# Query and key parts of two attention layers stored head by head as neighbouring rows, and loaded 32 partitions at a time

## The diff under test

The columns of the query and key weights (and biases) are permuted on the host, so that in q_parts and k_parts the four heads of a unit at one head column r lie in neighbouring rows. For one r the four heads then form one stretch of DRAM, (j t), instead of four rows apart. Layer 0's 307 selected keys go to a tensor of their own with rows of 307, and its matmuls read `ks` with heads 307 elements apart. The six products are reordered so that two groups with neighbouring parts (or the same part, read twice) are loaded by one transfer into 32 partitions: six transfers for a unit instead of twelve, with the same bytes. The sums of products are the same.

```diff
-QPART = [0, 0, 1, 1, 0, 2]
-KPART = [0, 1, 0, 1, 2, 0]
+QPART = [(0, 1), (0, 0), (1, 2)]
+KPART = [(0, 1), (1, 2), (0, 0)]
...
+        ks_of = [ks[:].rearrange("p a h t -> p a (h t)")[:, :, 0:G4 * TOPK].rearrange("p a (h t) -> p a h t", h=G4), ks[:]]
...
+        kd0 = nc.dram_tensor("k_parts_selected", [3, B, D, TOPK], BF16, kind="Internal").ap()
...
-            def load(layer, u, a):
-
-                nk = TOPK if layer == 0 else S
-                for src, dst, sel_, w in ((qd, qs, QPART, S), (kd, ks, KPART, nk)):
-                    for r, part in enumerate(sel_):
-                        rows_ = src[part].rearrange("b (g j r) t -> (b g) r j t", g=G4, j=G4)
-                        sp.dma_start(dst[16 * r:16 * r + 16, a, :, 0:w],
-                                     rows_[u, :, :, 0:w])\
-                          .then_inc(qk_in[layer][a], 16)
...
+            def load_two(layer, u, r, src, dst, parts_):
+
+                both = src.rearrange("s b (g r j) t -> s (b g) r (j t)", g=G4, j=G4)[:, u]
+                first, second = parts_
+                if first == second:
+                    both = both[first:first + 1].broadcast_to([2, HD, both.shape[2]])
+                else:
+                    both = both[first:second + 1]
+                sp.dma_start(dst[32 * r:32 * r + 32, u % 3, 0:both.shape[2]], both).then_inc(qk_in[layer][u % 3], 16)
+
+            def load(layer, u):
+
+                for r in range(3):
+                    load_two(layer, u, r, qd, qs[:].rearrange("p a h t -> p a (h t)"), QPART[r])
+                    load_two(layer, u, r, (kd0, kd)[layer], ks[:].rearrange("p a h t -> p a (h t)"), KPART[r])
...
-            for r in range(6):
-                load_group(0, r)
+            load(1, 0)
             store_pieces(NPC0 + 9, 7, q1, NPC0)
-            for r in range(6):
-                load_group(1, r)
+            load(1, 1)
...
-                        pe.wait_ge(qk_in[of][a], 192 * (v // 3) + 192)
+                        pe.wait_ge(qk_in[of][a], 96 * (v // 3) + 96)
...
-                                       ks[0:QROWS, a, hd + j, k0:k0 + w], start=(j == 0),
+                                       ks_of[of][0:QROWS, a, hd + j, k0:k0 + w], start=(j == 0),
...
+    def head_rows(w):
+        return w.reshape(w.shape[:-1] + (G4, G4, HD)).swapaxes(-1, -2).reshape(w.shape)
...
-        "wq": A(L0_attn_wq).T, "wk": A(L0_attn_wk).T, "wv": A(L0_attn_wv).T, "wo": A(L0_attn_wo).T,
+        "wq": head_rows(A(L0_attn_wq).T), "wk": head_rows(A(L0_attn_wk).T), "wv": A(L0_attn_wv).T, "wo": A(L0_attn_wo).T,
```

More of the change, by code:

```diff
@@ L535, in first_loads @@
                 sp.wait_ge(dve_left, 1)
-                load(0, 0, 0)
-                load(0, 1, 1)
+                load(0, 0)
+                load(0, 1)
             def clear_rows(i):
@@ L560, in attention_dma @@
                     sp.wait_ge(p_free[layer], steps.plan.ne * (v - 2) + 2)
-                    load(layer, v, v % 3)
+                    load(layer, v)
                     mrow(v - 1)
@@ L568, in q0 @@
                 b, i = divmod(i, 6)
-                return (qd, b, i // 2, (i % 2) * QW, QW) if i < 4 else (kd, b, i - 4, 0, TOPK)
+                return (qd, b, i // 2, (i % 2) * QW, QW) if i < 4 else (kd0, b, i - 4, 0, TOPK)
             store_pieces(0, NPC0 // B, q0, 0)
@@ L1640, in scores @@
                         hd = 2 * pair + j
-                        mm = pe.matmul(ps[0:n, 2 * pair + j, 0:w], ks[0:QROWS + 1, a, hd, c * chunk:c * chunk + n],
+                        mm = pe.matmul(ps[0:n, 2 * pair + j, 0:w], ks_of[layer][0:QROWS + 1, a, hd, c * chunk:c * chunk + n],
                                        qs[0:QROWS + 1, a, hd, qh * QW + q0:qh * QW + q0 + w],
@@ L2035 @@
         "loraB": np.tile(np.pad(A(L0_tok_lora_B).T, ((32 - R, 0), (0, 0))), (TQ, 1)),
-        "wq": A(L0_attn_wq).T, "wk": A(L0_attn_wk).T, "wv": A(L0_attn_wv).T, "wo": A(L0_attn_wo).T,
+        "wq": head_rows(A(L0_attn_wq).T), "wk": head_rows(A(L0_attn_wk).T), "wv": A(L0_attn_wv).T, "wo": A(L0_attn_wo).T,
         "wi1": A(L0_attn_wi1).T, "wi2": A(L0_attn_wi2).T,
-        "bq": A(L0_attn_bq).reshape(KD, P).T, "bk": A(L0_attn_bk).reshape(KD, P).T,
+        "bq": head_rows(A(L0_attn_bq)).reshape(KD, P).T, "bk": head_rows(A(L0_attn_bk)).reshape(KD, P).T,
         "bv": A(L0_attn_bv), "bo": A(L0_attn_bo),
@@ L2047 @@
         "wq_lat": A(L1_attn_wq_lat), "wk_lat": A(L1_attn_wk_lat), "wv_lat": A(L1_attn_wv_lat),
-        "wq_heads": A(L1_attn_wq_heads), "wk_heads": A(L1_attn_wk_heads), "wv_heads": A(L1_attn_wv_heads),
+        "wq_heads": head_rows(A(L1_attn_wq_heads)), "wk_heads": head_rows(A(L1_attn_wk_heads)), "wv_heads": A(L1_attn_wv_heads),
         "w_proj": A(L1_attn_w_proj), "b_proj": A(L1_attn_b_proj),
```

## The program it belongs to

```python
Q = (x @ wq.T + bq).reshape(B, S, H, hd).transpose(0, 2, 1, 3)     # layer 0; K, V alike
scores = jnp.einsum('bhqd,bhkd->bhqk', Q, K) / math.sqrt(hd)
scores = jnp.where(sparse_mask[:, None, None, :] == 0, -jnp.inf, scores)
attn = jax.nn.softmax(scores, axis=-1)
...
q = x @ wq_lat @ wq_heads                                          # layer 1; k, v alike
att = jnp.einsum('bhqd,bhkd->bhqk', q, k) * SCALE                  # causal mask, softmax
```

## Where the time went without the edit

| | before |
|---|---|
| time, median of 3 runs (lowest to highest) | 1023.63 us (1016.79 to 1029.51) |
| the profiled execution's own time; its span | 1016.43 us; 1014.7 us |
| PE matmul, DVE, ACT, POOL busy | 81%, 66%, 50%, 37% of the span |
| chain that ended last: DMA `ks<-k_parts`; SyncE's issue at L517 | 3%; 2% of the span |
| loads of `ks` from k_parts, 48 of 38.4 KB (layer 0) and 48 of 128 KB (layer 1), issue to landing | 4.7 us; 7.6 us |
| loads of `arena` (qs) from q_parts, 96 of 128 KB | 5.3 us |
| L1680 matmul, 640 of them in both layers | 183.8 us busy, mean 337 ns |
| DMA rate in the slices from 761 to 939 us (the experts of layer 1) | 242 to 302 GB/s |

### One profiled run, no edit

How to read it: one execution, slowest core, us unless ns; L and a number is a source line. 1 busy time by engine, 2 the same in 40 slices (tenths; PEclk the granted TensorE clock), 3 DMA queues, 4 the chain that set the end, 5 groups by cost and what they waited for, 6 DMA issues and landing times.

```text
span 1014.7 us, 15887 instructions
## 1 busy us (share of the span) xinstructions
PE 824.3 (81%) x5248; PEld 483.8 (48%) x5248; DVE 666.4 (66%) x1615; ACT 505.2 (50%) x793; POOL 375.5 (37%) x437
## 2 busy tenths in 40 slices
PE   2779789999899777974699999999977499998800
PEld 1345233333476554632244444444534388988700
DVE  3895767777347778696988888888454533346523
ACT  2233166676644786351146666666654156665500
POOL 7677300000007545675122221222117773065065
PEclk9989689999979999997789999999979599999955
DMA  5106925232432343137647666685006799799553
GB/s 150 25 32 123 199 54 78 42 56 28 135 108 80 110 131 100 40 124 140 110 63 160 142 138 114 122 159 146 2 1 257 296 298 286 242 302 283 176 165 103
DMA packets 133216, 135.01 MB, mean 133 GB/s; under 512 B 13936, under 2 KB 116624, under 8 KB 131984
## 3 DMA queue, kind: packets, MB, share of 16 engines
q1 hardware_dynamic: 124032, 107.77, 42.5%
q0 software_dynamic: 9104, 26.23, 8.8%
HBM read 74.03 MB, written 65.82 MB: 138 GB/s over the span
## 4 chain that ended last, share of the span: by engine, by line
PE 53%; DVE 12%; POOL 12%; DMA 8%; issue 7%; ACT 4%; SPq 4%; DVEq 0%; POOLq 0%; ACTq 0%
PE ps L1658 10%; PE ps L1680 9%; PE ps L1641 8%; PE ps L1596 6%; PE ps L1607 5%; POOL sorted_x L814 4%; DMA ks<-k_parts 3%; POOL sorted_x L787 3%; POOL oN L870 3%; PE ps L1583 3%; SPq L517 2%; PE ps L1668 2%; PE ps L1714 2%; DVE mA L930 2%; PE ps L1685 1%
## 5 line engine op out<-in xcount | busy, mean ns | idle before, releaser
L1333 ACT ACTIVATE arena<-ps 128x1024 f32<-128x1024 f32 (+5 forms) x288 | 240.8, 881 | 162.3 <-PE ps L1641 161.0
L1680 PE MATMUL ps<-ks,arena 96*128 96x307 bf16 (+4 forms) x640 | 183.8, 337 | 28.8 <-DMA ks<-k_parts 19.3
L1641 PE MATMUL ps<-arena,ks 97*128 97x512 bf16 (+5 forms) x576 | 154.8, 354 | 5.1 <-DMA arena<-mT 4.9
L930 DVE TENSOR_REDUCE mA<-ps 128x1 f32<-128x512 f32 (+3 forms) x216 | 135.4, 666 | 29.1 <-PE ps L1685 20.2
L1658 PE MATMUL ps<-arena 128*32 128x512 f32 (+5 forms) x1152 | 135.0, 541 | 1.6 <-POOL arena L756 0.5
L1680 PEld LDWEIGHTS ps<-ks,arena 96*128 96x128 bf16 x640 | 57.6, 99 | 155.3 <-issue 48.0
L930 DVE TENSOR_REDUCE mbf<-ps 128x1 bf16<-128x307 f32 x256 | 103.5, 472 | 25.3 <-PE ps L1680 24.7
L1263 DVE COPY tail<-wbig 128x512 f32 x128 | 55.6, 435 | 82.4 <-issue 49.2
L870 POOL DMA_INDIRECT oN<-sorted_y,wk_sb x64 | 62.0, 969 | 95.8 <-DMA sorted_y<-tail 67.1
L754 POOL TENSOR_TENSOR post<-eps 128x1 f32<-128x1 f32 x64 | 12.4, 194 | 195.2 <-ACT arena L1333 195.2
L1596 PE MATMUL ps<-tail 128*128 128x128 f32 x512 | 69.7, 280 | 8.5 <-ACT tail L1532 5.0
(11 more groups left out here) (223 smaller groups left out, 1405.4 us busy)
## 6 DMA issues: line engine op xcount, KB each, us to landing
ks<-sorted_x SPq DMA_DIRECT2D x64, 256.0 KB, 3.9
sorted_y<-tail SPq DMA_DIRECT2D x64, 256.0 KB, 3.1
sorted_x<-wk_sb SPq DMA_DIRECT2D x10, 1280.0 KB, 9.1
arena<-q_parts SPq DMA_DIRECT2D x96, 128.0 KB, 5.3
wbig<-in_e_w SPq DMA_DIRECT2D x8, 1024.0 KB
q_parts<-arena SPq DMA_DIRECT2D x16, 384.0 KB, 3.0
ks<-k_parts SPq DMA_DIRECT2D x48, 128.0 KB, 7.6
sorted_x<-wk_sb SPq DMA_DIRECT2D x2, 1792.0 KB, 11.6
```

The source lines that it names most:

```text
L930: nc.vector.tensor_reduce(o, ps[:, bank, 0:per * w].rearrange("p (j k) -> p j k", j=per), AX.X, ALU.max).then_inc(free[bank], 1)
L1333: nc.scalar.activation(pT[0:n, g % 2, 2 * pair:2 * pair + 2, 0:w], ps[0:n, 2 * pair:2 * pair + 2, 0:w], ACT.Exp).then_inc(p_in[layer], 1)
L1641: mm = pe.matmul(ps[0:n, 2 * pair + j, 0:w], ks[0:QROWS + 1, a, hd, c * chunk:c * chunk + n], qs[0:QROWS + 1, a, hd, qh * QW + q0:qh * QW ...
L1680: mm = pe.matmul(ps[:, bank, j * w:(j + 1) * w], qs[0:QROWS, a, hd + j, qt * P:(qt + 1) * P], ks[0:QROWS, a, hd + j, k0:k0 + w], start=(j ...
```

## A guess before measuring

Where the change acts, the kernel was taken as mostly bound by its engines, with key loads 3% of the chain. Gains of 6.5 + 4.6 + 3.5 = 14.6 us from 1023.6 us gave 1009 us, range 999 to 1020 us.

## Timing with the edit

Slower: a run takes 23.8% more time than it did.

| | before | changed |
|---|---|---|
| time, median (lowest to highest) | 1022.02 us (1016.79 to 1029.51), 4 runs | 1261.18 us (1259.09 to 1266.06), 4 runs |
| ratio, 95% interval | | 1.238 (1.233 to 1.244) |
| the profiled execution's own time; its span | 1016.43; 1014.7 us | 1266.06; 1264.3 us |
| mean granted clock of TensorE | 0.916 | 0.826 |

The change makes the kernel 239 us slower. Lines of the changed kernel's page: the span and PE's busy time, the packets, the hardware queue (packets, MB, share of 16 engines), and the chain that ended last.

The account below looks back on a forecast made before the run.

Parts of the forecast that it names:

- Later units are loaded early enough, so half as many issues in them buy nothing.: Units after each layer's start: key loads hold 3% of the chain, only at layer starts, so no gain there.
- Rows of 8 KB instead of 2 KB: Layer 1's start, unit 0's keys: 200 to 280 GB/s instead of 144, landing 6 to 8 us earlier, taken as 6.5.
- The second wait of layer 1, 4.58 us: Layer 1's start: TensorE's wait for unit 1's keys should go altogether, counted as 4.6 us.
- At layer 0's start twelve issues instead of 24: Fewer issues before the last stores of pieces: ScalarE's 5.43 us wait and what follows move forward by 3.5 us.
- The other side: Layer 0's matmuls: odd head offsets make them a quarter slower, about 40 us, near 1049 us; slower by over 2% 0.05.
- 2.7 us saved in a unit's load: Layer 1's start, unit 0's load: six issues fewer end the issuing some 2.7 us earlier.

## Looking back

### Why the prediction was wrong

The forecast was 1009 us, 1.4% faster, for a change that brought 1261 us. The main cause: the paired load is written with the two parts as its outermost dimension (2 x 16 rows x 8 KB), and such a transfer runs on two of the 16 DMA engines. With nothing but loads in flight the DMA share was 0.13 and the rate 52 GB/s, and two packets were in flight at a time; the kernel before had a share of 1.09 and 154 GB/s in loads alone. With the 16 rows walked first and everything else kept, the share was 0.98, the rate 221 GB/s, 16 or more packets were in flight for most of the time, and the kernel took 1008.75 us instead of 1261.18 us.

The Trainium skill has this as a rule: by its page DMA: Bandwidth & Descriptors, section "Why a DMA increments its semaphore by 16 and not by 1", a transfer is given the largest number of engines, up to 16, that divides the slowest dimension of both sides. By it 2 and 32 make two engines, 16 and 32 make 16. The trace agrees: shares of 0.13 and 0.98, and 1,344 packets more on the queue with the rows first, 14 for each of 96 loads.

TensorE's waits for keys, together with its wait at the delayed start of layer 0, grew from 22.1 to 235.1 us, which is 213.0 of the 249.6 us between the two spans. Its busy time grew by 40.2 us as well, for the same 5,248 matmuls, at a mean granted clock of 0.826 instead of 0.916. How much of these 40 us stands on the path was not measured apart.

Step by step:

- "Later units are loaded early enough, so half as many issues in them buy nothing." This is the step that failed. It priced the issues and took it for granted that a transfer still goes over all 16 engines. Nor had the loads time in hand, as the prediction read them, with key loads on the chain only where each layer starts. In the kernel before, TensorE already waited for three later units of layer 0:

```profile
160.39 0.43 PE L1680 MATMUL ps<-ks,arena 96*128 96x307 bf16 x2 [0.53 <-DMA ks<-k_parts]
179.12 0.43 PE L1680 MATMUL ps<-ks,arena 96*128 96x307 bf16 x2 [0.30 <-DMA ks<-k_parts]
216.21 0.44 PE L1680 MATMUL ps<-ks,arena 96*128 96x307 bf16 x2 [0.27 <-DMA ks<-k_parts]
```

  Their landings are 12.7 of the 32.7 us that key loads held on the chain. In layer 1, unit 3's last data came at 560.60 us, 4.6 us before its first matmul. On two engines a unit of layer 0 came every 35.70 us instead of 18.72 (210.49 to 246.19, and 199.22 to 217.94, between rows of maxima), one of layer 1 every 46.84 instead of 29.81. The two attentions lost 187 us by it. With 16 engines the step holds: walked rows first, the two attentions' stages differ from before by +0.06 and -0.04 us.
- Rows of 8 KB instead of 2 KB should bring layer 1's first load nearer to 200 to 280 GB/s, with unit 0 landing 6.5 us earlier. In the change as it was made, TensorE's first wait of layer 1 grew from 13.64 to 30.97 us. With rows first the data were there 10.39 us after the first issue (460.75 to 471.14) instead of 15.67, 5.3 us earlier, near to the size named. But the reason was wrong: with 8 KB rows in twelve loads of 16 partitions the rate in loads alone was 150 GB/s, as before (154), the data were there after 14.60 us, and the time was 1020.51 us, no change (ratio 0.999, 0.995 to 1.003).
- The second wait of layer 1, 4.58 us, put down to unit 1's keys, should go altogether. It did not: in the changed kernel it was 22.18 us, and with the rows first, where unit 1's six loads were all issued by 489.9 us, their last data packet ended at 495.76 us and PE's record names no DMA, TensorE still stood for 4.62 us until 502.12 us. The rows-first kernel's lines of PE and of VectorE there, from two timelines:

```profile
497.19 0.31 PE L1685 MATMUL ps<-causal,identb 128*128 128x128 bf16 x1
502.12 0.58 PE L1680 MATMUL ps<-ks,arena 96*128 96x128 bf16 x4 [4.62 <-issue]
...
496.45 2.47 DVE L930 TENSOR_REDUCE mA<-ps 128x1 f32<-128x512 f32 x4
498.84 2.47 DVE L930 TENSOR_REDUCE mB<-ps 128x1 f32<-128x512 f32 x4
```

  VectorE still takes unit 0's maxima until 501.3 us. In the kernel before the same reductions ended at 506.9 us (504.39 + 2.47), 0.6 us before the keys landed at 507.49. In both kernels TensorE started 0.8 us after the last reduction. Two things ended that wait almost together, and the profile names the later one. Taking it away was worth 0.6 us at most. That VectorE is the other of the two is read from the trace; no run took it away.
- At layer 0's start twelve issues instead of 24 should bring 3.5 us. As changed, that start lost 25.8 us: SyncE's issues took up to 4.87 us behind loads that only two engines carried, and the stores of the last pieces waited behind them. With the rows first TensorE's first maxima came 3.1 us earlier (104.70 for 107.83) and its first scores 4.4 us earlier (125.78 for 130.19), of which 0.6 us stood already at the first issue of the loads (87.73 for 88.33): the mechanism was right, and the size about so.
- The other side was named as the odd offsets of layer 0's heads, at 40 us. They cost nothing to be seen: 326 ns against 322 ns a matmul with the same offsets kept, and 397 against 392 ns where the scores are formed again. The 40 us were overpriced, too: in layer 0 the second forming of scores has 192 matmuls and not 256, and only two heads of four start on an odd element, so a quarter more on half of 67.7 + 58.9 us would have been 16 us. The strongest way to the slower side stood in the diff instead, in the order of one `rearrange`.

That 1009 us is almost what the rows-first kernel took does not make the sum right; it is in part luck. Its profile shows 3.1 and 5.2 us gained at the two starts, 8.3 of the 13.1 us between the medians (1021.83 and 1008.75). The rest lies within what differs from run to run in stages that neither the change nor a run touches: between the two attentions 206.4 us in the profile of before, 209.2 with the rows first, 212.5 with the twelve loads. Where the rest was gained stays open.

### What to carry to other kernels

Before a transfer's price is set by its bytes, rows and issues, look at which dimension is walked first on its DRAM side: a small one there (a pair, a broadcast) confined the transfers to that many engines here, two with 2 outermost and four with 4. A wait for a DMA at a DMA share far below 1, a share that is a whole number of sixteenths (0.13, 0.25), was the sign of it in the profiles, and the repair was to put the rows first and to choose the order of the partitions to suit. And a wait is worth only the distance to the next thing that would have ended it.

### What the runs showed of the hardware

- Two engines alone moved 52 GB/s, about 26 GB/s each; an 8 KB packet took 0.31 us at the median on two engines and on four. 16 engines on loads into 16 partitions moved 150 to 154 GB/s, below 10 GB/s each, at a full share, with 8 KB and with 2 KB rows. On pairs into 32 partitions 16 engines moved 221 GB/s, and an 8 KB packet took 0.64 us instead of 0.92 us. The last two differ in the order of rows and in the number of transfers too, so the width alone is not isolated.
- The Trainium skill's page SBUF — State Buffer, section "Door 1: The DMA port swizzle", says that partitions 0 to 15 reach four ports, with 104 GB/s measured for 1 MiB, and 0 to 31 eight, with 189 GB/s. The direction agrees with the runs; the rates here, of several loads queued one behind the other into different partitions, are higher (150 and 221 GB/s), and the measurement decides.
- At the median, issuing a paired load takes SyncE 0.59 us, whether two or 16 engines carry it (though up to 4.87 us with the queue backed up behind two); one of 16 partitions takes 0.42 us, or 0.43 us in the kernel before. Pairing saves a third of the issue time, then, and not half: the prediction counted 2.7 us saved in a unit's load, and 12 x 0.47 - 6 x 0.63 (with the gaps between issues) are 1.9 us.
